# One undivided load of a tile's adjacency rows in a two-layer graph attention kernel

### What is the reference?

```python
# layer 0
s = leaky_relu(x @ ks.T, 0.2); s = where(adj > 0, s, -9e15)
x = layernorm(x + softmax(s, 1) @ ks)
# layer 1: 4 heads of 32
Wh = (x @ W).reshape(N, 4, 32)
e = leaky_relu(src[:, None] + dst[None], 0.2); e = where(adj > 0, e, -9e15)
x = layernorm(x + elu(softmax(e, 1) @ Wh))
```

### Which lines change?

The load of a tile's adjacency rows is one transfer of 4 MB instead of two of 2 MB. The wait for the first half's landing and, from tile 4 on, the wait for the spill rows gathered for tile t-4 are gone. ScalarE's wait counts one landing per load instead of two. `settled` is a semaphore that nothing waits for.

```diff
             def load_adj(t, half, b):
 
-                sp.dma_start(adj_sb[:, b, 0:N // 2], adj[bass.ds(t * P, P), 0:N // 2]).then_inc(adj_in[b], 16)
-                sp.wait_ge(adj_in[b], half * 32 + 16)
-                if not isinstance(t, int) or t >= 4:
-                    sp.sem_inc(settled, 1)
-                    sp.wait_ge(spill_gathered[b], half * (16 * BLOCKS) - 16 * BLOCKS)
-                sp.sem_inc(settled, 1)
-                sp.dma_start(adj_sb[:, b, N // 2:N], adj[bass.ds(t * P, P), N // 2:N]).then_inc(adj_in[b], 16)
+                sp.dma_start(adj_sb[:, b, :], adj[bass.ds(t * P, P), :]).then_inc(adj_in[b], 16)
@@
             def hits(t, half, b):
-                act.wait_ge(adj_in[b], half * 32 + 32)
+                act.wait_ge(adj_in[b], half * 16 + 16)
```

### Where does the old version spend its time?

The page is one execution under the profiler, slowest core; times in us unless marked ns, Lnnn a source line. Parts: engine busy times, 40 slices in busy tenths (PEclk is TensorE's granted clock), DMA queues, the critical chain, the costliest instruction groups (busy, mean ns, idle before and its releaser), DMA issues.

```text
span 3009.3 us, 37913 instructions
## 1 busy us (share of the span) xinstructions
PE 1636.3 (54%) x9026; PEld 1389.3 (46%) x9026; DVE 1741.3 (58%) x9832; ACT 1064.1 (35%) x2433; POOL 2194.1 (73%) x2313
## 2 busy tenths in 40 slices
PE   2666666766766776766624444444444444444444
PEld 1555555555555555555523343343343343343343
DVE  3877777777777777777624434434434434444443
ACT  3666666666666666666311000000000100100100
POOL 2777777777777777777747777777777777777774
PEclk8787887887787787887756666666666666666666
DMA  8676666666676676675212222222222222222221
GB/s 320 237 260 231 235 257 233 232 258 234 231 259 235 231 258 236 231 261 205 53 34 57 57 57 57 57 57 57 57 56 57 57 56 56 57 57 57 57 56 40
DMA packets 113031, 435.65 MB, mean 145 GB/s; under 512 B 41008, under 2 KB 57648, under 8 KB 96560
## 3 DMA queue, kind: packets, MB, share of 16 engines
q1 hardware_dynamic: 39216, 281.36, 24.0%
q0 software_dynamic: 73728, 153.50, 21.6%
HBM read 426.18 MB, written 8.52 MB: 144 GB/s over the span
## 4 chain that ended last, share of the span: by engine, by line
POOL 43%; issue 19%; DVE 14%; DMA 12%; PE 10%; ACT 1%; POOLq 0%; DVEq 0%; SPq 0%; ACTq 0%
POOL keys L525 28%; POOL keys L497 13%; DMA keys<-in_L_gnn_ks_dram,idx 9%; PE ps_y L1214 5%; DVE prod L881 3%; POOL keys L504 3%; DMA keys<-wh_rows,idx 2%; DVE cols L756 1%; DMA adj_sb<-in_adj_dram 1%; DVE found L758 1%; PE ps_score L1168 1%; DVE cand L748 1%; DVE keys L1058 1%; PE ps_spill L1182 1%; PE ps_xs L1194 1%
## 5 line engine op out<-in xcount | busy, mean ns | idle before, releaser
L525 POOL DMA_INDIRECT keys<-wh_rows,idx x1152 | 1098.2, 953 | 385.4 <-issue 344.1
L497 POOL DMA_INDIRECT keys<-in_L_gnn_ks_dram,idx x960 | 912.9, 951 | 336.7 <-issue 283.2
L1214 PE MATMUL ps_y<-keys,ident 128*128 128x128 f32 x1920 | 372.8, 382 | 343.2 <-DVE keys L1075 343.2
L1214 PEld LDWEIGHTS ps_y<-keys,ident 128*128 128x128 f32 x1920 | 360.7, 294 | 359.0 <-DVE keys L1075 186.4
L543 ACT ACTIVATE hit<-adj_sb 128x8192 bf16<-128x8192 int32 x64 | 449.5, 7023 | 44.7 <-DMA adj_sb<-in_adj_dram 44.7
L1033 DVE TENSOR_TENSOR spread<-slot_hot,keys 128x100 f32<-128x100 f32 x192 | 39.2, 259 | 622.3 <-DMA keys<-wh_rows,idx 622.3
L1168 PE MATMUL ps_score<-spread,to_row 128*128 128x25 f32 (+1 forms) x768 | 148.9, 343 | 373.0 <-DVE spread L1033 345.5
L1214 PEld LDWEIGHTS ps_y<-weighed,ident 128*128 128x128 f32 x1920 | 321.8, 265 | 8.6 <-ACT weighed L601 8.6
L1214 PE MATMUL ps_y<-weighed,ident 128*128 128x128 f32 x1920 | 321.2, 346 | 8.0 <-ACT weighed L601 8.0
L1168 PEld LDWEIGHTS ps_score<-spread,to_row 128*128 128x128 f32 x768 | 127.1, 245 | 418.7 <-DVE spread L1033 360.8
L596 ACT ACTIVATE weighed<-keys,prob 128x128 f32<-128x128 f32 x960 | 293.2, 392 | 3.5
(11 more groups left out here) (140 smaller groups left out, 3035.3 us busy)
## 6 DMA issues: line engine op xcount, KB each, us to landing
adj_sb<-in_adj_dram SPq DMA_DIRECT2D x128, 2048.0 KB
keys<-in_L_gnn_ks_dram,idx POOLq DMA_INDIRECT x1152, 2.6
keys<-wh_rows,idx POOLq DMA_INDIRECT x1152
wh_rows<-wh_sb SPq DMA_DIRECT2D x64, 66.0 KB
out_dram<-x SPq DMA_DIRECT2D x64, 64.0 KB, 1.6
weighed<-in_L_gnn_a_dram SPq DMA_DIRECT2D x1, 128.0 KB, 4.8
w_ext<-in_L_gnn_W_dram SPq DMA_DIRECT2D x1, 64.0 KB, 2.0
x_sb<-in_x_dram SPq DMA_DIRECT2D x1, 0.5 KB, 21.3
```

Source lines behind the costliest of these rows:

```text
L497: pool.indirect_dma_start(out=keys[:, b, s, 0:D], out_offset=None, in_=ks, in_offset=bass.IndirectOffsetOnAxis(ap=idx[:, b, s:s + 1], axis ...
L525: pool.indirect_dma_start(out=keys[:, b, s, :], out_offset=None, in_=wh_dram, in_offset=bass.IndirectOffsetOnAxis(ap=idx[:, b, s:s + 1], a ...
L1214: mm(ps_y[:, 0:D], ident[:, :], rows[:, s, 0:D], start=(s == 0), stop=False)
```

### How long did it take before?

| what | value |
|---|---|
| time, median of 3 runs | 3010.82 us (3010.03 to 3011.12) |
| the profiled execution: time, span | 3011.52 us, 3009.3 us |
| GpSimd busy over the span | 2194.1 us (73%) |
| VectorE, ScalarE, TensorE busy | 1741.3, 1064.1, 1636.3 us |
| layer 0 gathers (L497, L504) | 960 of 951 ns and 192 of 947 ns |
| `hits` (L543) | 64 of 7023 ns, idle before them 44.7 us |
| `cols` (L756) on VectorE, idle for gathers | 169.5 us; 3.27 us ahead of 723.12 us |
| first half loads (L429) issued | 1.67, 12.52, 712.66, 735.52 us |
| second half loads (L435) issued | 11.07, 37.90, 711.50, 734.03 us |
| moved, 40 to 50 us, 715 to 717, 717 to 719 us | 416, 434, 440 GB/s |

### What happened to the run time?

Change in run time: +0.7%.

The changed kernel takes 3030.01 us (median, 3027.88 to 3032.01) against 3010.57 us for the kernel before in the same measurement: a ratio of 1.007, 95% interval 1.0058 to 1.0082. It is 19.4 us slower.

What follows compares the result with a forecast made beforehand. GpSimd's row gathers, 22.5 us a tile, were taken to bound the first pass, so only the head could gain: 2.5 us plus 2.3 us, 4.8 us together. 3010.8 - 4.8 = 3006.0 us, range 3003.5 to 3010.5.

Steps and rivals of the forecast that it cites:

- The head: First pass until GpSimd is saturated: loading without the wait between halves saves 2.5 us in tile 0, 2.3 in tile 1.
- nothing takes this gain back: Later first-pass tiles: the 4.8 us gain stays if the steady step keeps GpSimd's pace, 22.5 us a tile.
- The strongest way to be slower: Steady tiles: load starts about 2 us earlier over the seven early gathers, landing slips past margin; 3024 us, slower chance 0.1.
- 4.6 us of margin: Steady tile: next indices ready at 726.82 us, taken up by GpSimd at 731.42 us, 4.6 us later.
- some 20: Steady tile: the whole load lands some 20 us before ScalarE reads it, though ScalarE was hardly waiting there.
- 0.1 for slower: Whole kernel: chance 0.1 of ending slower, against 0.7 within 0.2% and 0.2 faster by over 0.2%.

### Why was the prediction wrong?

The prediction said 3006.0 us; measured were 3030.0 us against 3010.6.

**The head was right.** It was forecast that the load without a pause between halves starts GpSimd's first full tile 4.8 us earlier. It started 4.95 us earlier (71.14 against 76.09 us). The split over the first two tiles was slightly off: tile 0's conversion came 2.2 us earlier (forecast 2.5) and tile 1's another 2.6 us (forecast 2.3). In the forms of the kernel that keep only this effect, two loads of 2 MB or one load in pieces of 16 KB, both without waits, the kernel took 0.9984 of the time before (0.9975 to 0.9994 and 0.9974 to 0.9993), which is about 4.8 us less.

**The step that failed was that nothing takes this gain back, as a steady tile stays at GpSimd's pace of 22.5 us.** The prediction saw that the indices were ready 4.6 us before GpSimd took them up, and concluded that the loads could not matter to a steady tile. It took the undivided load for the same traffic. It is not: a half row was moved as one packet of 16 KB in 660 ns, a whole row is moved as one packet of 32 KB in 1300 ns. The row gathers share the DMA engines with the load, in packets of 4 KB. With longer load packets they land later: VectorE could use the seventh gather 6.9 us after its issue before and 10.4 us after the change. VectorE waits for a tile's first seven gathers before it finishes the lists of the next tile, so the indices came late, GpSimd idled up to 1.4 us ahead of a tile's first gather, and 62 tiles took 1424.3 us instead of 1400.5 (23.0 us each and not 22.6). Those late gathers, beside an undivided load in packets of twice the length, are the cause of the measured outcome. Two runs show it: the changed kernel with its row merely cut into pieces of 16 KB, still one load and no waits, took 3008.3 us against 3012.5; and the changed kernel with its load untouched but VectorE waiting for five gathers instead of seven took 3010.3 us against 3013.1, with GpSimd's waits for the indices of a tile's first gathers down from 21.4 to 0.6 us.

The idle time has two parts. Ahead of the first gathers of 32 tiles stand 18.8 us of it; ahead of the third gather of ten tiles, every fifth, stand another 6.3 us, for which the profile names no releaser. In these ten tiles the third gather never began less than 4.23 us after the instruction that wrote the tile's indices had started, in any kernel measured, so this part too appears only when the indices are late. Why those tiles have this second limit is open.

That gather packets wait their turn behind load packets is inferred; the traces show its effect, waits for the seventh gather of 6.4, 7.35 to 7.7 and 9.7 to 10.4 us from its issue, with load packets of 8, 16 and 32 KB and no waits between loads. The DMA records, matched to the gathers in order of time (an estimate), agree: the data of the seventh gather are in 5.6 us after its issue before and 8.7 us in the changed kernel, those of the first gather, ahead of the load, in 2.2 us in both. The Trainium skill, "DMA: Bandwidth & Descriptors", section "Queues, rings and completion order", has each DMA engine take turns between its queues and finish a whole packet of one before it goes on to the next. The traces agree in so far as the latency grows with the load's packet.

**The packets alone were not enough.** With packets of 32 KB in two transfers (the even rows, then the odd rows) and both waits kept, VectorE could use the seventh gather after 8.85 us, GpSimd waited in no tile and the time stayed the same (1.0005, 0.9996 to 1.0015). Without the waits, still in two transfers, it was 9.7 us, 8 of the 62 tiles began with a wait, and the tiles took 1403.7 us. The undivided load brought 10.4 us and 1424.3. So the missing waits moved the kernel on to the edge, and most of the loss came with the last 0.7 us. Whether the single transfer would be harmless with the spill wait kept was not run.

What the missing waits do is likely a matter of when the load starts. With them, half of each burst starts 2.4 us into GpSimd's tile, when the gathers for the spilled entries have landed, whatever VectorE and ScalarE do. Without them a load starts when ScalarE has converted the tile whose buffer it takes: 2.4 us into the tile in the run with five early gathers, 4.4 us in the changed kernel, where VectorE and so ScalarE are late. A late gather delays the conversion, and the next load then reaches further over the next gathers. The rows show the starts and the conversions; that this loop lengthens the wait is argued, since no run moved the start of the load alone. It does not give the last 0.7 us, as the two transfers without waits start at 4.3 us too.

**The strongest way to be slower was named, with a margin that was too wide and a false reason.** The prediction gave it as early gathers slipping past 4.6 us of margin. The margin is the time from the indices to GpSimd's first gather with them. The measured slip of 3.5 us would have been harmless by that figure. But from tile 2 on GpSimd never began a tile less than 1.08 us after its indices, so of 4.45 us on average only 3.4 could be used. And the load does not start earlier than before, as was supposed, but later (4.4 us into the tile against 2.4 and 3.7); an earlier start did not delay the gathers. That its price, 3024 us, is near the measured 3030 is therefore luck. (The load also lands 26 us ahead of its conversion by the DMA records, where the prediction had some 20; nothing hangs on it.) With 0.1 for slower, the chance was too small for a margin that the longer load could touch.

**What stays open.** Two transfers of 32 KB packets (even rows, then odd rows) without waits took 1.0001 of the time before (0.9991 to 1.001), the one transfer 1.007 and, measured again, 1.0069. VectorE could use the seventh gather after 9.7 and 10.4 us, on either side of where most tiles begin to wait. Whether the break between the two transfers or the order of rows makes these 0.7 us was not separated.

### What carries over to other kernels?

When a transfer is merged or split, look at the length of its contiguous pieces, not only at its bytes: here the small transfers beside it, which another engine waited for, came later the longer the pieces were. Cutting a whole row of 32 KB into halves, within one transfer or as two without waits, gave the gain of the merge (0.16%) without its loss. A margin read from a timeline counts from its floor, the shortest handover ever seen, and an engine with no idle time still depends on every chain that ends just ahead of it.

### What did the runs show of the hardware?

- A load to 64 adjacent partitions ran at half rate: a 32 KB packet took 2473 ns, where with the same 64 rows' worth of data spread over every second partition it took 1305 ns, and with all 128 partitions 1300 ns. The kernel became 8% slower. The Trainium skill, "SBUF — State Buffer", section "Door 1: The DMA port swizzle", has the step of 64 in the partition number choose between the two ports of a cluster, so that partitions 0 to 63 reach half of the ports; by its map every second partition reaches all of them. The trace agrees, with a factor of 1.9.
- When VectorE could use the seventh gather 3.5 us later than before, 62 tiles took 24 us more; at 2.8 us later it was some 3 us, and at 2.0 us later GpSimd waited in no tile. From tile 2 on, GpSimd's first gather never came less than 1.08 us after the instruction that wrote its indices had started, and in ten tiles (every fifth, from 11 to 56) its third never less than 4.23 us, for a reason that is open.
- GpSimd's own gather instruction stayed at about 950 ns (948 to 952 in the mean) in every kernel, whatever the load beside it.
